# Linear attention and a block-quantised feed-forward layer: V projection replaced by sums of normalised rows times phi(K), multiplied by the V weights once

### What does this kernel compute?

```python
# x: (2, 8192, 1024), 16 heads of 64
xn = layernorm(x)
# attention branch, on xn
a = rmsnorm(xn, scale1)
q, k, v = split(a @ qkv_w.T)
q, k = exp(-0.5*q*q), exp(-0.5*k*k)            # phi
kv = einsum('bhnd,bhne->bhde', k, v)           # sum over all rows of the batch
z = 1 / (einsum('bhnd,bhd->bhn', q, k.sum(2)) + 1e-6)
out = einsum('bhnd,bhde,bhn->bhne', q, kv, z)
x1 = xn + gamma * (out @ proj_w.T + proj_b)
h = gelu(rmsnorm(x1, scale2) @ conv1_w.T + conv1_b)
attn = x1 + gamma * (h @ conv2_w.T + conv2_b)
# feed-forward branch, on xn; fq = quantise to FP4 and back, by blocks of 16
g, u = fq(xn) @ fq(w_gate).T, fq(xn) @ fq(w_up).T
ffn = fq(silu(g) * u) @ fq(w_down).T
y = x + attn + ffn
```

### Which lines change?

The V projection of each tile goes. The kernel forms G = (normalised rows) transposed times phi(K), 1024 x 1024, summed over all rows, and multiplies it by the V weights once: kv = phi(K)' (xn Wv) = (phi(K)' xn) Wv. G has 16 blocks of 128 x 512; each is summed over a group of 8 tiles in PSUM. Three blocks stay in PSUM banks of their own (`PERM`) over the whole stage; the other 13 are added into float32 sums in SBUF by VectorE after every group (`g_sum`). For the column sums of phi(K), the rows get a column of ones; since a normalised row sums to zero, one column (`DROP`) is left out of G and its V weights are subtracted from the others (`fold_v`). Thirteen tiles of phi(K) and sixteen of normalised rows are kept. Eight `tail` beats, `q0` and `kvm` stand in place of `fin`.

Around it: the planner's budgets and the layout of SBUF are new; the own rows for the quantisation are loaded again; the output projection has five row buffers instead of three and writes x1 alone; the convolutions come after five units instead of seven, and their weights are prepared during the output projection. The second convolution's weights are scaled by ScalarE and transposed by DMA, its bias matmul goes, its result is copied by ScalarE and added in DRAM by an accumulating DMA, and x and the bias are added by VectorE in the down stage (`down_pre`). The diff, cut to its core:

```diff
+DROP = 896
+GT = 8
+KR = 13
+XR = 16
+XNB = 2080
+SPREAD = (4, 3, 3, 3, 3, 0, 0, 0)
+PERM = {0: 5, 5: 6, 10: 7}
+HELD = [m for m in range(16) if m not in PERM]
+NV = 8
...
+def g_banks(t):
+    g, i = t // GT - 1, t % GT
+    if g < 0:
+        return []
+    m0 = sum(SPREAD[:i])
+    return [(g, m) for m in range(m0, m0 + SPREAD[i])]
...
-    beats = [('kv', t) for t in range(T_all)]
-    beats += [('fin', 0)]
+    beats = [('kg', t) for t in range(T_all)]
+    beats += [('tail', i) for i in range(8)]
+    beats += [('q0', 0), ('q0', 1), ('kvm', 0)]
...
-    beats += units[:7]
-    rest, tail, done = units[7:], 8, 0
+    beats += units[:5]
+    rest, tail, done = units[5:], 8, 0
...
-        if kind == 'kv':
-            cd += 7.3 - 3.0 * stat.count(b)
-            cp += 7.3
-            r = b - norm_beat(T_all - T_own) - 1
-            if 0 <= r < T_own:
-                items.append(Item('x', r, b))
-                cd -= 6.0
-                cp -= 3.2
-        elif kind == 'fin':
-            cd += 8.0
-            cp += 12.0
+        room = 2
+        if kind == 'kg':
+            n = len(g_banks(a))
+            dur = 3.45 + 1.73 * n
+            cd += dur - 1.4 - 0.62 * sum(m not in PERM for _, m in g_banks(a))
+            cp += dur
+            if a < 6:
+                room = 0
+                cd = cp = 0.0
+        elif kind == 'tail':
+            cd += 0.9
+            cp += 3.4
+        elif kind == 'q0':
+            cd += 4.0 if a == 0 else 3.0
+            cp += 4.0
+            room = 1
+        elif kind == 'kvm':
+            cd += 4.0
+            cp += 6.0
+            room = 1
         elif kind == 'qn':
-            cd += 1.5
+            cd += 1.4
             cp += 2.0
+            room = 1 if a % 2 else 0
         elif kind == 'proj':
-            cd += 4.2 if a < T_own // 2 else 0.8
-            cp += 2.4 if a < T_own // 2 else 0.0
+            cd += 5.0 if a < 8 else (1.6 if a < 12 else 2.0)
+            cp += 5.0 if a < 8 else 2.0
...
         elif kind == 'conv1':
             cd += 6.9
             cp += 6.9
         elif kind == 'conv2':
-            cd += 5.6
-            cp += 5.0
-        room = 3
-        if kind == 'kv':
-            room = 2 if a < T_all - 2 else 0
-        elif kind == 'fin' or (kind == 'qn' and a % 4 != 3):
-            room = 0
-        while jobs and room and kind != 'unit':
-            k = jobs[0][0]
+            cd += 6.9
+            cp += 6.0
...
-        def v_copy(t, hh):
-            ac.wait_ge(P_v, 2 * t + hh + 1)
-            ac.wait_ge(G_init, 6 if t < 2 else 7)
-            if t >= 3:
-                ac.wait_ge(P_kv, t - 2)
-            engine.copy(vext[t % 3][:].rearrange("p (h e) -> p h e", e=65)
-                        [:, hh * 8:hh * 8 + 8, 0:64],
-                        B[kv_bank(t, 2 + hh)][:].rearrange("p (h e) -> p h e", e=64)).then_inc(A_v, 1)
...
+        def conv2_copy(t, hh):
+            ac.wait_ge(P_c2, 2 * t + hh + 1)
+            if t >= 2:
+                ac.wait_ge(L_ob[t % 2], 16 * (t // 2))
+            else:
+                e = fold_last[4 + t]
+                if e < 16:
+                    ac.wait_ge(A_c1, e + 1)
+                else:
+                    ac.wait_ge(A_c2, e - 15)
+            engine.copy(ost[t % 2][:, hh * 512:(hh + 1) * 512], B[6 + hh][:]).then_inc(A_ce, 1)
...
+        def g_sum(g, m):
+            w = nth(g, m)
+            ve.wait_ge(P_g, 16 * g + m + 1)
+            if g == 0:
+                ve.wait_ge(A_fold0, 4)
+                ve.wait_ge(V_wk, 4)
+                engine.tensor_copy(gsum[m][:], B[g_bank(g, m)][:]).then_inc(V_g, 1)
+            elif g < NG - 1:
+                ve.wait_ge(V_g, w - 12)
+                engine.tensor_tensor(gsum[m][:], B[g_bank(g, m)][:], gsum[m][:], ALU.add
+                                     ).then_inc(V_g, 1)
+            else:
+                kc, h = m // 2, m % 2
+                ve.wait_ge(V_g, nth(g, kc - 4) + 1 if kc >= 5 else w - 12)
+                engine.tensor_tensor(gb[kc][:, h * 512:(h + 1) * 512], B[g_bank(g, m)][:],
+                                     gsum[m][:], ALU.add).then_inc(V_g, 1)
...
+        def fold_v(kc):
+            f = 9 + kc
+            ve.wait_ge(L_sg[stage(f)], stage_use[f])
+            ve.wait_ge(L_const[4], 16)
+            ve.wait_ge(V_row, 1)
+            ve.wait_ge(P_k, 2 * T_all)
+            engine.scalar_tensor_tensor(wv[kc][:], sg[stage(f)][:], s1v[:, kc:kc + 1],
+                                        sg[0][:], ALU.mult, ALU.subtract).then_inc(V_wv, 1)
...
+        def down_pre(t):
+            ve.wait_ge(L_yo[t % 4], 16 * (t // 4 + 1))
+            ve.wait_ge(L_xf[t % 4], 16 * (t // 4 + 1))
+            engine.tensor_tensor(yo[t % 4][:], yo[t % 4][:], xf[t % 4][:], ALU.add
+                                 ).then_inc(V_yp, 1)
+            ve.wait_ge(V_yp, 2 * t + 1)
+            ve.wait_ge(G_cb, 1)
+            engine.tensor_tensor(yo[t % 4][:], yo[t % 4][:], gcb[:], ALU.add
...
+            if kind == 'kg':
+                sums = [(g, m) for g, m in g_banks(a) if m not in PERM]
+                for g, m in sums[:1]:
+                    g_sum(g, m)
+                for it in old[:1]:
+                    round_blocks(it)
+                for g, m in sums[1:2]:
+                    g_sum(g, m)
                 for p in stats_of.get(b, []):
                     stats(p)
...
+                for it in new[:1]:
+                    scale_blocks(it)
+                for g, m in sums[2:]:
+                    g_sum(g, m)
...
+                    for it in old[:1]:
+                        round_blocks(it)
+                    old = old[1:]
+                    w = width(a[0])
+                    it = hitem[a]
...
-        def x_sum(t):
+        def x1_store(t):
             gp.wait_ge(V_x1, 2 * t + 2)
-            gp.wait_ge(G_n, t + 1)
-            k = xo_buf[t]
-            engine.tensor_tensor(xo[k][:], x1[t % 3][:], xo[k][:], ALU.add
-                                 ).then_inc(G_xo, 1)
-            gp.wait_ge(G_xo, t + 1)
-            engine.dma_start(d_oa[t * 128:(t + 1) * 128, :], xo[k][:]
-                             ).then_inc(L_oa[k], 16)
...
-        def oat_load(t):
-            gp.wait_ge(L_oa[xo_buf[t]], xo_use[t])
-            if t >= 2:
-                gp.wait_ge(L_ob[t % 2], 16 * (t // 2))
-            else:
-                gp.wait_ge(G_xo, T_own)
-                gp.wait_ge(V_xn2, T_own)
-                gp.wait_ge(A_c1, 16)
-                gp.wait_ge(G_c2, 16)
-            engine.dma_start(oat[t % 2][:], d_oa[t * 128:(t + 1) * 128, :]
-                             ).then_inc(L_oat[t % 2], 16)
-
-        def oat_store(t):
-            gp.wait_ge(V_oa, 2 * t + 2)
-            engine.dma_start(d_oa[t * 128:(t + 1) * 128, :], oat[t % 2][:]
-                             ).then_inc(L_ob[t % 2], 16)
+            engine.dma_start(d_oa[t * 128:(t + 1) * 128, :], x1[t % 5][:]
+                             ).then_inc(L_oa[t % 5], 16)
+
+        def conv2_add(t):
+            gp.wait_ge(A_ce, 2 * t + 2)
+            gp.wait_ge(L_oa[t % 5], 16 * (t // 5 + 1))
+            engine.dma_start(d_oa[t * 128:(t + 1) * 128, :], ost[t % 2][:],
+                             accum_op=ALU.add).then_inc(L_ob[t % 2], 16)
...
-        def project(bank, t, part, hh, done):
+        def keys(t, h):
             xt, i = xT[(t // 4) % 4], t % 4
+            if 2 <= t < 8:
+                pe.wait_ge(A_ksq, 2 * (t - 2) + h + 1)
+            elif t == 8:
+                pe.wait_ge(A_ksq, 2 * 6 + h + 1)
+            elif t > 8:
+                pe.wait_ge(A_ksq, 2 * (t - 1) + h + 1)
             for kc in range(8):
-                mm = engine.matmul(bank[:], xt[:, kc, i * 128:(i + 1) * 128],
-                                   wq_[part, kc][:, hh * 512:(hh + 1) * 512],
+                mm = engine.matmul(B[k_bank(t, h)][:], xt[:, kc, i * 128:(i + 1) * 128],
+                                   wk[kc][:, h * 512:(h + 1) * 512],
                                    start=kc == 0, stop=kc == 7)
-            mm.then_inc(done, 1)
+            mm.then_inc(P_k, 1)
+
+        def g_part(g, m):
+            kc, h = m // 2, m % 2
+            pe.wait_ge(A_kphi, GT * g + GT)
+            if m not in PERM:
+                w = nth(g, m)
+                e = w - last_w
+                if w < 3:
+                    pe.wait_ge(A_ksq, 16)
+                elif e < 3:
+                    pe.wait_ge(V_g, w - 2)
+                elif e < 5:
+                    pe.wait_ge(A_ksq, 2 * T_all)
+                else:
+                    pe.wait_ge(V_g, w - 4)
+            elif g == 0:
+                pe.wait_ge(A_tr, 4)
+                pe.wait_ge(V_tr, 4)
+                pe.wait_ge(G_init, 2 + XR)
+            lo = 128 * kc + (1 if kc == 7 else 0)
+            bank = B[g_bank(g, m)]
+            for i in range(GT):
+                t = GT * g + i
+                first = i == 0 and (g == 0 or m not in PERM)
```

(106 more changed lines are left out.)

1010 lines of the change are left out of this document (562 added, 448 removed).

### What does the profiler show before the change?

One profiled execution on the slowest core, in us unless ns is written; L12 is line 12 of the kernel. 1 busy time (PEld: TensorE's weight loads), 2 busy tenths in 40 slices (PEclk: granted clock), 3 DMA queues, 4 the chain that ended last, 5 costly groups with the idle time before them and its releaser, 6 DMA issues.

```text
span 1477.3 us, 20701 instructions; the slowest of 8 cores (1457.9 to 1477.3 us)
## 1 busy us (share of the span) xinstructions
PE 1346.2 (91%) x6496; PEld 612.1 (41%) x6496; DVE 1052.4 (71%) x1256; ACT 688.6 (47%) x1017; POOL 544.2 (37%) x474
## 2 busy tenths in 40 slices
PE   2899999988899998988787979999999999989998
PEld 1344444434444443333233424444444456434443
DVE  4488788888999983788479999899789866011111
ACT  4577677556588867666362433245224512200000
POOL 3224343555433351467626664343343323000000
PEclk9899999999999999999999989999999999999999
DMA  9697789887655329579983627524432168884991
GB/s 292 203 254 204 209 249 222 225 220 221 172 141 129 96 92 237 152 196 246 236 257 107 157 93 143 143 93 107 114 132 90 58 158 173 167 165 121 187 191 72
DMA packets 273867, 248.39 MB, mean 168 GB/s; under 512 B 224848, under 2 KB 224864, under 8 KB 273760
## 3 DMA queue, kind: packets, MB, share of 16 engines
q1 hardware_dynamic: 234768, 113.85, 36.8%
q0 software_dynamic: 30928, 108.05, 22.6%
q10 hardware_dynamic: 8064, 25.17, 6.0%
HBM read 129.56 MB, written 64.49 MB: 131 GB/s over the span
## 4 chain that ended last, share of the span: by engine, by line
PE 40%; DVE 20%; DMA 16%; issue 13%; ACT 4%; POOL 3%; SPq 2%; DVEq 0%; ACTq 0%; POOLq 0%
PE ps L1470 14%; PE ps L1517 8%; PE ps L1499 6%; DVE val L1034 5%; PE ps L1488 5%; DVE scl L1019 4%; DMA val<-w_gate 4%; DMA val<-w_up 3%; PE ps L1317 3%; DMA xn2d<-xn 2%; PE ps L1350 2%; DVE scl L1022 2%; SPq L607 2%; DVE bnb L985 2%; DVE inv L1025 2%
## 5 line engine op out<-in xcount | busy, mean ns | idle before, releaser
L1317 PE MATMUL ps<-w,xT 128*128 128x512 bf16 x2048 | 468.4, 386 | 41.8 <-ACT vext L790 19.9
L1186 POOL TENSOR_TENSOR out<-val,scl 128x1024 bf16<-128x1024 f32 x126 | 246.3, 1955 | 518.6 <-DVE val L1037 518.4
L1470 PE MATMUL ps<-rg,xqT 128*128 128x512 bf16 (+1 forms) x1536 | 317.9, 368 | 30.3 <-DVE val L1130 28.7
L1317 PEld LDWEIGHTS ps<-w,xT 128*128 128x128 bf16 x2048 | 198.7, 99 | 283.9 <-issue 70.4
L1470 PEld LDWEIGHTS ps<-rg,xqT 128*128 128x128 bf16 x1536 | 150.7, 99 | 192.9 <-issue 47.9
L1027 DVE TENSOR_TENSOR val<-val,inv 128x1024 f32<-128x1024 f32 x126 | 188.2, 1493 | 13.9 <-DVE inv L1025 0.9
L814 ACT ACTIVATE mag<-val 128x1024 f32<-128x1024 f32 x126 | 132.5, 1052 | 100.4 <-DVE val L1027 97.6
L1034 DVE SCALAR_TENSOR_TENSOR val<-mag,val 128x1024 f32<-128x1024 f32 x126 | 169.3, 1344 | 13.6 <-ACT mag L814 13.6
L1037 DVE SCALAR_TENSOR_TENSOR val<-mag,val 128x1024 f32<-128x1024 f32 x126 | 167.9, 1332 | 13.8 <-DVE val L1034 0.9
L1019 DVE TENSOR_REDUCE scl<-val 128x64 f32<-128x1024 f32 x126 | 151.9, 1206 | 29.9 <-DMA val<-w_up 12.7
L1517 PE MATMUL ps<-wd,hqT 128*128 128x512 bf16 x704 | 152.4, 379 | 1.8 <-DMA hqT<-hqd 1.8
(11 more groups left out here) (91 smaller groups left out, 1221.7 us busy)
## 6 DMA issues: line engine op xcount, KB each, us to landing
xb<-x_all SPq DMA_DIRECT2D x64, 512.0 KB, 5.8
cst<-conv_wT SPq DMA_DIRECT2D x32, 512.0 KB, 5.4
val<-w_gate POOLq DMA_DIRECT2D x22, 512.0 KB, 6.2
val<-w_up POOLq DMA_DIRECT2D x22, 512.0 KB, 6.0
val<-w_down POOLq DMA_DIRECT2D x22, 512.0 KB, 4.9
hqd<-out POOLq DMA_DIRECT2D x44, 256.0 KB, 2.8
xo<-x_all SPq DMA_DIRECT2D x16, 512.0 KB, 5.9
oad<-xo POOLq DMA_DIRECT2D x16, 512.0 KB, 6.0
```

Source lines behind the costliest of these rows:

```text
L1186: engine.tensor_tensor(blk(out[sl][:]), blk(val[sl][:]), scl[sl][:].unsqueeze(2).broadcast_to([128, 64, QB]), ALU.mult).then_inc(G_out, 1)
L1317: mm = engine.matmul(bank[:], xt[:, kc, i * 128:(i + 1) * 128], wq_[part, kc][:, hh * 512:(hh + 1) * 512], start=kc == 0, stop=kc == 7)
L1470: mm = engine.matmul(bank[:, 0:w], xqT[kc][:, t * 128:(t + 1) * 128], ring[occ % 2][m][kc][:, 0:w], start=kc == 0, stop=kc == 7)
```

### How long did it take before?

| | before |
|---|---|
| time, median of 2 runs | 1480.0 us (1478.32 to 1481.68) |
| profiled execution | 1479.36 us, span of its slowest core 1477.3 us |
| spans of the 8 cores | 1457.9 to 1477.3 us |
| TensorE matmul busy | 1346.2 us (91%) |
| VectorE busy | 1052.4 us (71%) |
| ScalarE busy | 688.6 us (47%) |
| GpSimd busy | 544.2 us (37%) |
| chain that ended last | PE 40%, DVE 20%, DMA 16%, issue 13% |

### Faster or slower?

The kernel now needs 16.5% more time.

The changed kernel takes 1729.67 us (median of 11 runs, 1712.46 to 1790.79), against 1479.56 us before in the same comparison: ratio 1.1646, 95% interval 1.1596 to 1.1696. The forecast was 1432 us, in a range of 1395 to 1468 us. The kernel became 16% slower, a side to which the forecast gave a chance of 0.09.

A forecast was written before the change was run, and what follows sets the result against it. The prediction took TensorE and VectorE to bound the K/V stage almost together. Its terms summed as 28 + 5 + 7 - 4 + 12 = 48 us gained, giving 1432 us, range 1395 to 1468 us.

The forecast's parts named there:

- moved weight work: Units: 83 us of weight work leaves the K/V stage for them; with lost conv2 additions and earlier convolutions, 5 us gained.
- The sum stage gains 28 us: 64 beats of the K/V stage: forecast gain of 28 us, taken between the TensorE and VectorE estimates.
- 48 (TensorE): K/V stage: if only TensorE counted, a beat falls from 7.67 to 6.91 us, 48 us in all.
- 11 (VectorE full with sums): K/V stage: with sums added and weight work leaving, VectorE's group falls only from 61.3 to 59.9 us, 11 us in all.
- The 104 additions: K/V stage: VectorE adds 104 banks of sums at 0.69 us each, 72 us, 9.0 us a group.
- 61.3 us a group: K/V stage: VectorE's time per group before the change, forecast to fall to 59.9 us.
- the additions lost after conv2: After conv2, VectorE loses 32 additions at 0.69 us, 22 us; counted within the 5 us gained in the units.
- the earlier convolutions: Units: convolutions start two units sooner; counted within the 5 us gained together with moved weight work and lost additions.
- The bias matmuls go: After conv2: 32 bias matmuls at 0.216 us each go, 7 us gained.
- the V product: Product with the V weights: adds about 4 us.
- The accumulating stores and the five row buffers: Near the end of conv2, stores replace load, add and store; output projection gets five buffers; together 12 us gained.
- The strongest way to the other side: Sums keep the stage at 7.67 us a beat, moved work costs units 30 us: about 1495 us; no separate chance.

### Why was the prediction wrong?

The main cause is a part of the diff that the forecast did not price: the new order in which VectorE takes the quantisation items (blocks of weights, of the core's own rows and of the products h, each scaled by VectorE, passed to ScalarE for an absolute value, and rounded by VectorE) among the gate and up products, the units. Each item is rounded right behind its own scaling, so VectorE waits for the absolute value from ScalarE (129 us in the units and convolutions, 12 us before), and the products that free the PSUM banks of the units stand behind the rounding, so TensorE waits for them 94 us instead of 29. With the old order alone put back the kernel takes 1618.4 us instead of 1729.7 (ratio to before 1.094 instead of 1.165), TensorE's wait for the products is 15 us, and the units and convolutions take 583.5 us instead of 690.3; with the new order alone put into the kernel before it takes 1539.4 us instead of 1480 (ratio 1.039). It costs about 105 us in the changed kernel against 58 there; twelve more weight items stand among the units of the changed kernel, but what the difference comes from was not isolated. The Trainium skill says in "DVE: scalar operands, raw-bit mode, write accounting and state across instructions" (section 5, Flops that outlive an instruction) that VectorE's queue is one in-order queue. The trace agrees: at 1214.65 us a product that TensorE had waited 5.49 us for started right behind two roundings, the first of which had waited 1.31 us.

The second cause is the moved weight work: the last down weight is quantised behind the last unit, and the transposed loads of the down weights and of h wait for it. With the old order kept, six gate and up weight items moved back into the sum stage (the 64 beats that read all rows) and the last down weight item in beat 148 instead of 166 of 193 took the kernel from 1618.4 to 1556.5 us (ratio 1.094 to 1.046) and the 77 us gap ahead of the down product to none, though 47 us of waiting for the transposed h stand within the product then, against 8 with the old order alone. The two together are 176 of 243 us (from the ratios: 0.071 and 0.048 of 0.165, times 1480 us).

Point by point:

- *The sum stage gains 28 us, between 48 (TensorE) and 11 (VectorE full with sums).* It lost 14 us: the first query starts at 565.4 us instead of 551.3. The step that failed is that VectorE, beside TensorE, sets the length of a beat, and that every beat costs the mean. The 104 additions cost the 0.69 us each that the forecast gave them, but VectorE is busy 78 us of 100 instead of 92, and six more weight items did not lengthen the stage. The forecast also counted VectorE's 61.3 us a group before as all work, where at 91.5 us of 100 it worked 56. TensorE waits 52 us there for ScalarE's squares of K, against 6 before, in the three beats of each group of eight that hold only 3.5 us of matmuls; the rise is about as much as the 48 us that TensorE alone would have gained. Fitting the mean of a group hid that the beats are unequal: the heavy ones run without a gap, the light ones are too short for the tile's other work. With the sums over six beats instead of five that wait fell to 39 us and the stage ended 24 us earlier, though the whole kernel's gain (ratio 1.077 against 1.094) is within the intervals, and in the profiled execution the down product took 24 us longer instead.
- *The moved weight work, the additions lost after conv2 and the earlier convolutions come to 5 us gained in the units.* This is the step that missed most: the units and convolutions took 89 us more. The failed step is the assumption that only the amount of work moved, with every wait between the engines left as it was. The volume was judged about right, as with the old order they take 583.5 us, 18 less than before with all twelve additional items; the order of the work was not looked at. What the late items cost lay elsewhere, in the transposed loads behind them, and the forecast had nothing for the 76 us ahead of the down product.
- *The bias matmuls go (7 us), the V product adds 4 us.* Nothing speaks against the first. The V product was priced right: its 72 matmuls run from 575.8 to 579.7 us. The stage of the queries around it took 11 us more, where the forecast had nothing beyond those 4.
- *The accumulating stores and the five row buffers gain 12 us.* The output projection took 31 us more: TensorE waits 30.7 us for the rows x1, once 21.4 us. With the old order of the items it took 41 us more, so the new order of the items is not the reason. In that stretch the sync engine issues the transposed loads of the core's own rows (about 5 us each), moved there from the query stage, between those of the rows x1. That this sequence of loads is the cause was only read from the trace, not tried. What the accumulating stores gave was not measured by itself.
- *The strongest way to the other side: 1495 us, with 30 us more in the units.* Its direction came true, but its mechanism, VectorE filled with sums and items, is not the one that acted, and the time was passed by 235 us.

Open after the runs: with the old order and the early items 4.6% are left. In the profiled executions, 78 us apart, that is 39 us in the output projection, 48 us in the down product, where x is read anew, and 13 us up to the output projection, against 22 us won in the units. None of them was isolated. In the down product the loads of h begin 12 us ahead of it instead of 38, and 22 of them took 57 us to issue instead of 41, with the DMA engines full in both cases.

### What carries over to other kernels?

Where an item passes back and forth between two engines that each work in program order (here VectorE scales, ScalarE takes the absolute value, VectorE rounds), the order "scale the new one, then round the old one" hides the other engine, and the reverse order exposed it on nearly every item here; it also matters that whatever frees the bottleneck's buffers stands first in its beat. Work that is moved out of a full stage has to be followed to its last consumer: here items that fitted the units by volume ended behind them, and the transposed loads that wait for them had nothing left to hide under. Budget a pipelined loop by its lightest beat as well as by its mean, since every beat still carries a whole tile's work on the other engines.

### What did the runs show of the hardware?

Some of VectorE's instructions were shorter after the change. The product with the broadcast reciprocal (f32, 128 x 1024) took 1.49 us on average before and 1.23 us after, and the first rounding 1.34 and 1.23 us, while GpSimd's busy time fell from 544 to 444 us. The maximum over blocks (1.21 us) and the second rounding (1.33 and 1.32 us) stayed as they were. The product's time goes with GpSimd's work and not with the order of the items: with the old order in the changed kernel it took 1.23 us beside 444 us of GpSimd, with the new order in the kernel before 1.47 us beside 536. Single rows before show a small instruction held for the length of one of GpSimd's (VectorE and GpSimd timelines):

```profile
1100.69 2.08 DVE L1022 TENSOR_SCALAR scl<-scl 128x64 f32<-128x64 f32 x1
...
1108.15 0.20 DVE L1022 TENSOR_SCALAR scl<-scl 128x64 f32<-128x64 f32 x1
```

```profile
1100.77 1.94 POOL L1186 TENSOR_TENSOR out<-val,scl 128x1024 bf16<-128x1024 f32 x1
```

The first ends 0.06 us after GpSimd's instruction does; the second met none. Of the 126 such instructions of this core, the 38 that overlap an arithmetic instruction of GpSimd took 1.17 us on average, and 36 of them end within 0.15 us of it; the other 88 took 0.21 us. The Trainium skill states in "GPSIMD Engine Reference" (section 1, Specifications) that GpSimd shares its SBUF interfaces with VectorE, with contention for VectorE instructions in a two-port mode or with two SBUF inputs. The rows agree, with 2.08 against 0.20 us for the same instruction.

A wait of TensorE cost more than itself: behind the wait of 5.49 us the granted clock was 0.50 for the first 1.5 us, and the next 16 matmuls took 5.12 us, where the 16 behind them took 3.62. The mean granted clock of the slowest core fell from 0.973 to 0.917 from before to after, while TensorE's busy time stayed (1346 and 1353 us) and its idle time grew.
